# Between the second attention stage and its experts: scatter turns, two weight loads and the row ids

### What does this kernel compute?

```python
x = x + _L1_xattn_ref(_layernorm(x, axis=-1), ctx_1024, ...)      # stage c
x = x + _L1_ffn_ref(_layernorm(x, axis=-1), ...)                  # stage d
# _L1_ffn_ref
gate_logits = xt @ Wg + bg
top_v, top_i = jax.lax.top_k(gate_logits, TOPK)                   # TOPK = 2 of E = 8
seq = jnp.cumsum(expert_label, axis=0) * expert_label             # place of a token in its expert's list
valid = (seq > 0) & (seq <= capacity)                             # capacity = 640
...
h = jax.nn.silu(jnp.einsum('ecd,edh->ech', disp, W1)) * jnp.einsum('ecd,edh->ech', disp, W2)
out = jnp.einsum('ech,ehd->ecd', h, W3)
```

### Which lines change?

Scatters of a group of four go out one tile per iteration, seven iterations after the group's first tile began. The last such group (tiles 24 to 27) goes out in iterations 30 and 31, two tiles in each. The tiles of the short groups go out four iterations after their own. Before, at most two scatters were put in an iteration up to 28 and four from 29 on: tiles 22 and 23 in iteration 29, 24 and 25 in 31, 26 and 27 in 32, 28 and 29 in 33, 30 in 34 and 31 in 35. Now tile 22 is in 29, tiles 23, 24 and 25 in 30, tiles 26 and 27 in 31, and tiles 28 to 31 in 32, 33, 34 and 35. The third and fourth weight loads are issued before SyncE's wait for the scatters, not after the ids' loads. The ids are no longer copied to a dense tile; the gathers read them from the loaded table.

```diff
-            def c_sync(sp, first_weights):
+            def c_sync(sp, first_weights, next_weights):
...
                 for p in range(2):
                     sp.wait_ge(x3_st[p], nth(NB - 2 + p))
                     sp.wait_ge(xs_st[p], nth(NB - 2 + p))
+                next_weights(sp)
                 for p in range(NS):
                     sp.wait_ge(scat[p], scattered(len(GROUPS) - NS + (p - len(GROUPS)) % NS))
...
                 turn = {}
-                at = 0
                 for b in range(NB):
                     g, j, n = group_of[b]
-                    for k in range(2):
-                        at = max(at, b - j + n + 3)
-                        if len(turn.get(at, ())) == (2 if at < NB - 3 else 4):
-                            at += 1
-                        turn.setdefault(at, []).append((b, k))
+                    if n == RG:
+                        at = b + n + 3 if b < NB - 2 * RG else NB - 2 + j // 2
+                    else:
+                        at = b + 4
+                    turn.setdefault(at, []).extend([(b, 0), (b, 1)])
                 assert max(turn) == NB + 3
...
-            gi = sa("gi", [P, E * CBLK], I32)
...
+            def next_weights(sp):
+                for u in range(2, 4):
+                    load_weights(sp, u, u)
+
             def d_sync(sp):
...
-                for u in range(2, 4):
-                    load_weights(sp, u, u)
...
                 pool.wait_ge(d_clear, 1)
-                for i, (first, last) in enumerate(((0, CBLK), (CBLK, E * CBLK))):
-                    pool.wait_ge(d_ids[i], 16)
-                    pool.tensor_copy(gi[:, first:last], slot_ids[:, first:last, 0:1].rearrange("p k a -> p (k a)")).then_inc(d_idx, 1)
-                    pool.wait_ge(d_idx, i + 1)
-                    if i == 0:
-                        for k in range(CBLK):
-                            pool.indirect_dma_start(xg[:, 0, k, :], None, xs[1], bass.IndirectOffsetOnAxis(ap=gi[:, k:k + 1], axis=0)).then_inc(g_ld[0][k], 16)
-
                 def offsets(e, k):
-                    j = e * CBLK + k
-                    return bass.IndirectOffsetOnAxis(ap=gi[:, j:j + 1], axis=0)
+                    return bass.IndirectOffsetOnAxis(ap=slot_ids[:, e * CBLK + k, 0:1], axis=0)
+
+                pool.wait_ge(d_ids[0], 16)
+                for k in range(CBLK):
+                    pool.indirect_dma_start(xg[:, 0, k, :], None, xs[1], offsets(0, k)).then_inc(g_ld[0][k], 16)
+                pool.wait_ge(d_ids[1], 16)
```

More of the change, by code:

```diff
@@ L2187, in second_experts @@
             rowsum = sa("rowsum", [P, CBLK, D])
-            d_ids, d_idx, w_ld = load_sems("d_ids"), psem("d_idx"), load_sems("d_weights")
+            d_ids, w_ld = load_sems("d_ids"), load_sems("d_weights")
             g_ld = [[sem(f"d_gather{p}_{k}") for k in range(CBLK)] for p in range(2)]
@@ L2475, in d_dve @@
                 add_rows(E - 1)
-            return d_sync, d_pool, d_act, d_pe, d_dve, first_weights
+            return d_sync, d_pool, d_act, d_pe, d_dve, first_weights, next_weights
         a_sync, a_pool, a_act, a_pe, a_dve, a_clear = first_attention()
@@ L2484, in build @@
         c_sync, c_pool, c_act, c_pe, c_dve, c_weights, c_scaled, c_first_rows, c_fold_pe, c_fold_act, c_fold_dve = second_attention()
-        d_sync, d_pool, d_act, d_pe, d_dve, d_first_weights = second_experts()
+        d_sync, d_pool, d_act, d_pe, d_dve, d_first_weights, d_next_weights = second_experts()
         with nc.Block() as block:
@@ L2491, in _ @@
                 b_sync(sp, c_first_rows)
-                c_sync(sp, d_first_weights)
+                c_sync(sp, d_first_weights, d_next_weights)
                 d_sync(sp)
```

### What does the profiler show before the change?

One profiled execution on the slowest core, in us unless ns is written; L12 is line 12 of the kernel. 1 busy time (PEld: TensorE's weight loads), 2 busy tenths in 40 slices (PEclk: granted clock), 3 DMA queues, 4 the chain that ended last, 5 costly groups with the idle time before them and its releaser, 6 DMA issues.

```text
span 1498.9 us, 37452 instructions
## 1 busy us (share of the span) xinstructions
PE 1355.2 (90%) x12922; PEld 1105.1 (74%) x12922; DVE 850.2 (57%) x2352; ACT 816.6 (54%) x1907; POOL 668.9 (45%) x936
## 2 busy tenths in 40 slices
PE   5999999998349999999999699999993999999996
PEld 4777777776226666667666599999982998988896
DVE  4677878777613222332232377777774666666664
ACT  2787777875125555554554355555552554454443
POOL 3225455455463333333310356777756444444322
PEclk7999999999569999999999899999995999999998
DMA  4334334432038999999898133333323433433331
GB/s 120 103 105 120 96 100 116 106 107 51 19 79 176 185 213 181 180 173 162 160 165 156 54 99 89 86 88 94 90 61 76 127 117 115 132 121 105 123 114 52
DMA packets 280856, 172.97 MB, mean 115 GB/s; under 512 B 212990, under 2 KB 259296, under 8 KB 280676
## 3 DMA queue, kind: packets, MB, share of 16 engines
q1 hardware_dynamic: 257940, 134.79, 39.0%
q0 software_dynamic: 18608, 32.21, 8.4%
q10 hardware_dynamic: 4128, 3.57, 0.8%
HBM read 93.44 MB, written 31.97 MB: 84 GB/s over the span
## 4 chain that ended last, share of the span: by engine, by line
PE 58%; DMA 4%; issue 3%; POOL 3%; DVE 2%; ACT 2%; another core or an unknown queue 0%; DVEq 0%; POOLq 0%; ACTq 0%; SPq 0%
PE psum L2307 14%; PE psum L1357 11%; PE psum L1344 11%; PE psum L2323 7%; PE psum L1827 3%; PE psum L1908 3%; PE psum L1833 3%; PE psum L1898 2%; DMA b_hT<-b_h 2%; POOL dram_ids L1674 1%; DMA c_yg<-dram_expert_rows,c_gi 1%; PE psum L1877 1%; PE psum L1874 1%; PE psum L2291 1%; ACT c_prT L1758 1%
## 5 line engine op out<-in xcount | busy, mean ns | idle before, releaser
L1275 DVE SCALAR_TENSOR_TENSOR b_h<-b_hid,b_h 128x1024 f16<-128x1024 f32 x71 | 87.0, 1225 | 281.8 <-ACT b_h L1307 281.0
L2307 PE MATMUL psum<-d_xT,d_w 128*128 128x256 f16 (+1 forms) x2304 | 228.9, 256 | 1.5 <-issue 1.5
L1357 PE MATMUL psum<-arena,b_hT 128*128 x1704 | 203.6, 276 | 16.4 <-DMA b_hT<-b_h 9.3
L1344 PE MATMUL psum<-arena,b_xT 128*128 x852 | 197.9, 383 | 22.5 <-DMA b_xT<-b_x 22.2
L2307 PEld LDWEIGHTS psum<-d_xT,d_w 128*128 128x128 f16 x2304 | 199.2, 98 | 21.5 <-issue 2.4
L1357 PEld LDWEIGHTS psum<-arena,b_hT 128*128 128x128 f16 x1704 | 167.2, 99 | 56.9 <-issue 22.5
L1344 PEld LDWEIGHTS psum<-arena,b_xT 128*128 128x128 f16 x852 | 84.2, 99 | 111.7 <-issue 27.6
L1185 POOL DMA_INDIRECT b_xg<-dram_normed,b_gi x71 | 67.1, 945 | 206.2 <-DVE b_x L1268 194.5
L1302 ACT ACTIVATE b_hid<-psum 128x512 f32<-128x512 f32 x142 | 84.5, 597 | 134.9 <-PE psum L1344 79.1
L2367 ACT ACTIVATE d_sg<-psum 128x256 f32<-128x256 f32 (+1 forms) x192 | 65.9, 348 | 146.5 <-PE psum L2307 136.8
L2425 DVE SCALAR_TENSOR_TENSOR d_hf<-psum,d_sg 128x256 f32<-128x256 f32 (+1 forms) x192 | 71.2, 379 | 104.7 <-ACT d_sg L2367 84.8
(11 more groups left out here) (320 smaller groups left out, 2940.6 us busy)
## 6 DMA issues: line engine op xcount, KB each, us to landing
d_wst<-in_L_w SPq DMA_DIRECT2D x64, 384.0 KB
stage<-in_L_w SPq DMA_DIRECT2D x32, 512.0 KB
dram_expert_rows<-b_ys SPq DMA_DIRECT2D x71, 128.0 KB
ctxT<-in_ctxT SPq DMA_DIRECT2D x64, 128.0 KB
dram_normed<-xn SPq DMA_DIRECT2D x64, 128.0 KB
x<-in_x SPq DMA_DIRECT2D x32, 128.0 KB, 5.2
dram_x<-xnew SPq DMA_DIRECT2D x32, 128.0 KB
c_x<-dram_x SPq DMA_DIRECT2D x32, 128.0 KB
```

What stands on the lines that cost most here:

```text
L1275: dve.scalar_tensor_tensor(out=h16[:, p, 1, :], in0=hid[:, p, :], scalar=H_SCALE, in1=h16[:, p, 0, :], op0=ALU.mult, op1=ALU.subtract).the ...
L1344: i = pe.matmul(psum[:, 1 + 2 * p + half, :], xT[:, j % NT, px, c, :], weights(e, c, pw, half * 512, 512), start=(n == 0), stop=(n == len( ...
L1357: i = pe.matmul(psum[:, 6 + p, 0:D], hT[:, p, ph_, c, :], weights(e, 2 + c // 4, pw, (c % 4) * D, D), start=(n == 0), stop=(n == len(terms ...
L2307: i = pe.matmul(psum[:, q, m * n:(m + 1) * n], w16[:, fc % RING, pw, col:col + P], xT[:, p, px, c, at:at + n], start=(k == 0), stop=(k == ...
```

### What were the times without the change?

| quantity | value |
|---|---|
| time, median of 3 runs | 1497.77 us (1496.53 to 1501.08) |
| the profiled execution's own time | 1500.77 us |
| its span | 1498.9 us |
| TensorE matmul busy | 1355.2 us (90%) |
| VectorE, ScalarE, GpSimd busy | 850.2, 816.6, 668.9 us |
| the 64 scatters of stage c (L1674), busy | 66.1 us |
| last normalised tile stored by SyncE | 1137.44 us |
| first two weight loads issued by SyncE | from 1126.86 us |
| ids' loads issued | from 1148.47 us |
| third and fourth weight loads issued | from 1149.46 us |
| first transpose of gathered rows on TensorE | 1155.95 us, after 14.47 us idle |

### Faster or slower?

Change in run time: +0.44%.

The changed kernel takes 1506.35 us (median of 21 runs, 1501.27 to 1510.53), the kernel before 1499.5 us (21 runs, 1495.56 to 1503.28) measured beside it. The ratio is 1.0044, with a 95% interval from 1.0033 to 1.0055, so about 6.6 us are lost. The time lies above the predicted range.

The account below looks back on a forecast made before the run. The loop's last iterations were taken to go at the pace of a chain through all engines, with GpSimd's norm in it. Terms +1.3 - 0.6 + 1.0 - 0.5 gave about +1.2 us: 1499.0 us, range 1495.4 to 1502.0.

Parts of the forecast that it names:

- The delay of that norm: Norm of tile 29 on GpSimd: four scatters (about 5 us) ahead start it near 1124, some 3 us late.
- the failed step: Loop's last iterations: scatters ahead of the norms make the last norm end about 2.6 us later, near 1139.4.
- the 1 us given back: Earlier in the loop: one iteration with two scatters fewer ahead of `norm1` gives back about 1 us.
- The following iterations: Norms of tiles 30 and 31, behind four and two scatters: the last norm ends about 2.6 us later.
- Two scatters fewer at the end: After the last norm: six scatters left, not eight; 2.5 us less on paper, at most about 1.7 us.
- The weight loads: SyncE's queue: two 384 KB loads issued ahead of the ids delay the ids by up to 1 us.
- The copy: Between the ids' load and the gather: dropping the copy saves 0.6 to 0.7 us on the path.
- Relief for the gathers: Gathers after the ids' load: weight loads issued earlier win the gathers about 0.5 us.

### Why was the prediction wrong?

The prediction was +1.2 us, within 0.3%. The kernel became 6.6 us slower (ratio 1.0044, 1.0033 to 1.0055). Places in the traces are given in us after the start of the last gather of the attention stage, and "the stretch" is the time from there to the first expert matmul: 58.09 us before, 63.69 us with the change.

- **Main cause.** GpSimd issues the scatters in program order with the second norm's three small instructions. The change puts four scatters (tiles 24 and 25) directly ahead of the norm of tile 29. They occupied GpSimd from 1113.65 to 1119.28 us of the span while the norm's statistics were ready at 1114.18, and ScalarE (4.92 us) and TensorE (5.62 us) stood still until it came. With the new turns alone in the kernel before, the stretch grew from 58.09 to 62.51 us and the time by 0.20% (0.03 to 0.36%). With the old turns put back in the changed kernel the time was that of before (ratio 0.9997, 0.9979 to 1.0015). With none, two or four scatters in that place the norm started at 19.57, 21.63 and 24.48 us.
- **The delay of that norm: right in kind, too small; the first half of the failed step.** The prediction put the norm near 1124, some 3 us late, and gave back about 1 us for fewer scatters one iteration earlier: about 2 us net. Its own terms, slots at 1119.65 and 5 us of scatters, give 1124.65, which is already 3.9 us late before the 1 us is given back. Measured, it started 3.96 us late net (20.37 and 24.33), with the slots 1.12 us earlier. So the 1 us given back was right. But from the slots to the norm passed 6.21 us: 0.51 us to the first scatter, 5.63 us for the four, and 0.07 us. Between the first and the second stood a gap of 1.13 us. A gap of 1.02 us stands at the same place in the kernel before, but the estimate counted 0.30 us.
- **The following iterations: the second half of the failed step.** The prediction had the last norm 2.6 us late. It was 5.61 us late, as the delay grew by another 1.65 us after the norm of tile 29. The prediction did not ask what TensorE's clock does after the hold-up: after the gap of 5.62 us the granted clock was 0.50. The path from that norm to the start of the next gate (16 matmuls) took 7.07 us, not 5.82. The gate itself took 3.40 us, not 2.02, and ate what the change should have won there, as it freed the norm of tile 30 from the scatters that had held it 1.09 us. The last 0.39 us are the two scatters of tile 28, now ahead of the norm of tile 31. The prediction had seen the scatters there and left the clock out. That the clock costs this is read from the traces; no run changes it alone.
- **Two scatters fewer at the end: gained, as bounded.** From the last norm to the last scatter it took 9.36 us, not 10.81, so 1.45 us were won. The prediction bounded this at 1.7 us, because two scatters must follow the last tile's slots. That step held. The last scatter started 4.16 us later all the same, not 1.3 us.
- **The weight loads: wrong in place and too small.** The prediction gave the ids up to 1 us of delay, as they stand behind the loads in the same queue. The ids were not slower: 2.01 us from their issue to landing, and 1.98 before. The last scatter was: the ids' load could be issued only 3.71 us after the scatter's start, before 2.15 us, so 1.56 us were lost. With the loads put back behind the ids it was 2.16 us. With the early loads alone in the kernel before it was 2.41 us, as there they had been issued 2.33 us ahead of the scatter, and in the change 1.06 us ahead.
- **The copy: nothing won.** The prediction took 0.6 us. From the ids' load to the first gather passed 2.81 us with the copy and 2.79 us without. The gather now waits for the DMA's signal itself and starts 0.78 us after the ids have landed. Before, the copy started 0.14 us after, took 0.19 us, and the gather came 0.51 us later.
- **Relief for the gathers: nearly nothing.** The prediction took 0.5 us. The first rows did arrive sooner: TensorE's first transpose came 2.84 us after the first gather's start, before 4.67 us. But the first expert matmul stands behind the transposes of four gathers, and GpSimd issues one each 1.27 us; it came 7.12 us after the first gather, before 7.22 us.
- **The chances.** Slower by over 0.3% had 0.08. The range counted the size of each term as known within 1 us, but the last norm alone was 3.0 us later than forecast.

What stays open is how the 6.6 us split between turns and loads. The changed kernel with only the weight loads put back ran at 1.0005 (0.9988 to 1.0023), so by the times either of the two edits put back brings the kernel to within noise of before, and the turns alone cost 3.0 us (0.4 to 5.4) and the loads alone nothing (0.9999, 0.9982 to 1.0015). The traces give the turns the larger part: 4.4 us with the turns alone, and 1.6 to 1.7 us for the loads on top of them. But with only the loads put back the trace's stretch is still 3.9 us longer than before (61.98 against 58.09 us), which the interval of the time just excludes. One trace stands for each kernel, and in the changed kernel with the old turns put back it held 2.5 us (60.58 against 58.09 us) that the times don't show. So the traces show where the time goes, and its size only to 1 or 2 us.

The page "DMA: Bandwidth & Descriptors" of the Trainium skill, section "SWDGE vs HWDGE vs iDMA", says that DMAs from GpSimd and those from SyncE are fed to different queues in each DMA engine, and that the engine takes turns between them. Separate queues did not keep the small scatter free of the two large loads here: its landing went from 2.15 to 3.71 us. No row shows what the engines did packet by packet.

The same section says that a core of GpSimd computes each descriptor of such DMAs in software. The trace agrees as far as it shows: the 64 scatters of the changed kernel keep GpSimd busy for 0.97 to 1.43 us each, with a median of 1.05 us.

### What carries over to other kernels?

Before moving DMA issues to an earlier iteration, list what stands behind them in the same engine's program and who waits for it. An issue that costs 1.27 us is free behind the last thing that others wait for, and can cost its full time ahead of it. Here only one part of the new table, the move of tile 23's two scatters one iteration later, looked useful: alone it gave a stretch of 57.20 us, against 58.09, and a time 0.15% lower, at the edge of the noise. Early scatters issued behind the norm of tile 29, not ahead of it, would be the next thing to try; no run did that. When a stretch ends in a wait for small writes to land, keep large loads out of the last microseconds before it, or issue them early enough that they have passed.

### What did the runs show that was not expected?

- A dense copy of the DMA's indices ahead of an indirect DMA cost nothing on this path: from the ids' load to the first gather passed 2.76 to 2.81 us in the five kernels with it, and 2.79, 2.80 and 2.71 us in the three without.
- In all eight traces the first scatter of tile 24 is followed by a gap of 1.01 to 1.13 us on GpSimd, where the next ones have 0.30 us. What fills it the profile does not say.
- Two loads of 384 KB held the landing of a scatter up until 4.69 to 4.77 us after the first of them had been issued, in all three kernels that had them there.
- The gate was slow after a shorter gap too: with two scatters ahead of the norm TensorE was idle for 3.07 us, and the next gate took 3.75 us, at a granted clock of 0.50.
